# Building a routing list from two engines' tables in turn, with token numbers folded into one table, and a later turn of the second tile

## The diff under test

The tables that ScalarE makes now hold the token number: relu(token - token x |place - iota|) in place of relu(1 - |place - iota|). So the half-tile table AA of these eight items is used as it is, and the token numbers are multiplied into AA only for the ten items whose ONEB tables VectorE makes; the table RT is gone. TensorE takes the items in the order TAKEN, which mixes ScalarE's (0 to 7) with VectorE's (8 to 17). The first places of the experts (BASE) and their ends (END) are two views of one row ENDS that begins with a zero, so that the subtraction for BASE is left out; and the place within a half tile, with its sign turned (BB), comes from the unrounded sum in one operation ahead of AQ. NIOTA and NTOKEN are negated constants, made early in the program. In the expert part, TensorE turns the second tile between the two halves of the first tile's first layer, not ahead of it, without its one filler.

```diff
--- before.py
+++ after.py
@@ -159,7 +159,7 @@
                   for i, x in enumerate(s.split(":"))) for s in ORDER.split()]
 
 
-FILL = "kvr:0:0=3 kvr:0:1=1 logits:2=2 logits:3=3 rank=5 list=11 xt:0=10 xt:1=1"
+FILL = "kvr:0:0=3 kvr:0:1=1 logits:2=2 logits:3=3 rank=5 list=11 xt:0=10"
 
 
 def fillers():
@@ -168,6 +168,7 @@
 
 
 WKV_PARTS = 8
+TAKEN = (0, 1, 2, 3, 8, 9, 10, 11, 12, 4, 5, 13, 14, 15, 16, 17, 6, 7)
 WARM = 4
 TWICE = "2b"
 ON_ACT = "20 21 a3 b2 g2"
@@ -215,7 +216,7 @@
 
 def moe_jobs():
     out = [("b1",), ("rank",), ("list",)]
-    out += [("xt", 0), ("xt", 1), ("h", 0, 0), ("h", 0, 1), ("xt", 2)]
+    out += [("xt", 0), ("h", 0, 0), ("h", 0, 1), ("xt", 1), ("xt", 2)]
     for j in range(0, PAIRED, 2):
         out += [("h", j + 1, 0), ("h", j + 1, 1), ("h", j + 2, 0), ("h", j + 2, 1)]
         out += [("xt", j + 3), ("xt", j + 4), ("y", j), ("y", j + 1)]
@@ -482,9 +483,10 @@
 
         NC2 = 2 * TILES
         NACT = 8
-        NDVE = (NC2 - NACT + 1) // 2
+        NDVE = (NC2 - NACT) // 2
+        assert NACT == TILES - 1
         ONEB = rcarve(NC2 * 64).rearrange("p (i b) -> p i b", b=64)
-        RT, AA = (rcarve(NC2 * 2 * MT).rearrange("p (i a) -> p i a", a=2 * MT) for _ in range(2))
+        AA = rcarve(NC2 * 2 * MT).rearrange("p (i a) -> p i a", a=2 * MT)
 
         qat = {"q": 0, "k": 0}
 
@@ -496,9 +498,12 @@
 
         MK, TMP = (qcarve(2 * TILES * E)[0:T].rearrange("p (c e t) -> p c e t", c=2, e=E) for _ in range(2))
         M12, CUM, EXC, SF = (qcarve(TILES * E)[0:T] for _ in range(4))
-        IXF, DD, TE, END, BASE, SL, AQ, BB = (qcarve(NC2)[0:T] for _ in range(8))
+        IXF, DD, TE, ENDS, RAW, SL, AQ, BB = (qcarve(NC2)[0:T] for _ in range(8))
+        BASE, END = ENDS[:, 0:E], ENDS[:, 1:1 + E]
         TG = qcarve(NC2, "k")[0:T]
         HALF = qcarve(2 * MT, "k")[0:T]
+        NIOTA = qcarve(64, "k")[0:T]
+        NTOKEN = qcarve(TILES, "k")[0:T]
         EJC = qcarve(MT * E, "k")[0:T].rearrange("p (j e) -> p j e", e=E)
         EJ = qcarve(MT, "k")[0:T]
         GF = rcarve(TILES * E).rearrange("p (t e) -> p t e", e=E)
@@ -950,10 +955,11 @@
             act.wait_ge(bb_ready, 1)
             for i in range(NACT + 2):
                 if i < NACT:
-                    A(ONEB[:, i, :], const_("iota", T)[:, 0:64], ACT.Abs, bias=BB[:, i:i + 1], scale=-1.0).then_inc(apart_ready, 1)
+                    A(ONEB[:, i, :], const_("iota", T)[:, 0:64], ACT.Abs, bias=BB[:, i:i + 1]).then_inc(apart_ready, 1)
                 if i >= 2:
                     act.wait_ge(apart_ready, i - 1)
-                    A(ONEB[:, i - 2, :], ONEB[:, i - 2, :], ACT.Relu, bias=1.0, scale=-1.0).then_inc(table2_ready, 1)
+                    A(ONEB[:, i - 2, :], ONEB[:, i - 2, :], ACT.Relu, bias=const_("token", T)[:, i - 2:i - 1],
+                      scale=NTOKEN[:, i - 2:i - 1]).then_inc(table2_ready, 1)
 
             A(KB[:, NH:NH + 1], CH[:, 0:1], ACT.Gelu)
 
@@ -1021,6 +1027,8 @@
             half = HALF.rearrange("p (a j) -> p a j", a=2)
             for a in range(2):
                 ch.then(TS(half[:, a, :], const_("slot", T)[:, 0:MT], 64.0 * a, None, ALU.add))
+            ch.then(TS(NIOTA, const_("iota", T)[:, 0:64], -1.0, None, ALU.mult))
+            ch.then(TS(NTOKEN, const_("token", T), -1.0, None, ALU.mult))
             dve.wait_ge(loaded["tokb"], 16)
 
             def tok(t):
@@ -1246,6 +1254,7 @@
             iota = const_("iota", T)
             slot = const_("slot", T)
             ixf = IXF.rearrange("p (c t) -> p c t", c=2)
+            ch.then(dve.memset(ENDS[:, 0:1], 0.0))
             ch.step(CP(ixf, TIX[:, :, 0:2].rearrange("p t c -> p c t")))
             ch.step(TTR(MK, bc(iota[:, 0:E].unsqueeze(1).unsqueeze(3), [T, 2, E, TILES]), bc(ixf.unsqueeze(2), [T, 2, E, TILES]), ALU.is_equal))
             ch.step(TTR(M12, MK[:, 0], MK[:, 1], ALU.add))
@@ -1264,24 +1273,26 @@
             ch.step(TS(TE[:, 0:E], ps[0:T, T:T + E], 63.5, WHOLE, ALU.add, ALU.add))
             ch.step(TS(TE[:, 0:E], TE[:, 0:E], WHOLE, None, ALU.subtract))
             ch.step(dve.tensor_tensor_scan(END[:, 0:E], const_("ones", T)[:, 0:E], TE[:, 0:E], 0.0, ALU.mult, ALU.add))
-            ch.step(TTR(BASE[:, 0:E], END[:, 0:E], TE[:, 0:E], ALU.subtract))
             et = lambda x: x.rearrange("p (e t) -> p e t", e=E)
             freed(TTR(et(SF), et(ps[0:T, 0:TILES * E]), bc(BASE[:, 0:E].unsqueeze(2), [T, E, TILES]), ALU.add), ("rank",))
             taken(dve, ("rank",))
             ch.step(TTR(TMP, MK, bc(et(SF).unsqueeze(1), [T, 2, E, TILES]), ALU.mult))
             ch.step(RED(SL.rearrange("p (c t) -> p c t", c=2), TMP.rearrange("p c e t -> p c t e"), AX.X, ALU.add))
 
-            ch.step(TS(AQ, SL, -31.5, WHOLE64, ALU.add, ALU.add))
-            ch.step(TS(AQ, AQ, WHOLE64, None, ALU.subtract))
-            ch.step(TTR(BB, SL, AQ, ALU.subtract))
-            dve.sem_inc(bb_ready, 1)
-            ch.step(TTR(AA, bc(HALF.unsqueeze(1), [T, NC2, 2 * MT]), bc(AQ.unsqueeze(2), [T, NC2, 2 * MT]), ALU.is_equal))
-            for c in range(2):
-                i = slice(TILES * c, TILES * (c + 1))
-                TTR(RT[:, i, :], AA[:, i, :], bc(const_("token", T).unsqueeze(2), [T, TILES, 2 * MT]), ALU.mult).then_inc(rt_ready, 1)
+            ch.step(TS(RAW, SL, -31.5, WHOLE64, ALU.add, ALU.add))
+            STT(BB, RAW, WHOLE64, SL, ALU.subtract, ALU.subtract).then_inc(bb_ready, 1)
+            ch.step(TS(AQ, RAW, WHOLE64, None, ALU.subtract))
+            for lo, hi in ((0, NACT), (NACT, NC2)):
+                ins = TTR(AA[:, lo:hi, :], bc(HALF.unsqueeze(1), [T, hi - lo, 2 * MT]), bc(AQ[:, lo:hi].unsqueeze(2), [T, hi - lo, 2 * MT]), ALU.is_equal)
+                if lo == 0:
+                    ins.then_inc(rt_ready, 1)
+            ch.step(ins)
+            halves = AA[:, NACT + 1:NC2, :]
+            ch.then(TTR(AA[:, NACT, :], AA[:, NACT, :], bc(const_("token", T)[:, NACT:TILES], [T, 2 * MT]), ALU.mult))
+            ch.then(TTR(halves, halves, bc(const_("token", T).unsqueeze(2), [T, TILES, 2 * MT]), ALU.mult))
+            dve.wait_ge(bb_ready, 1)
             for i in range(NACT, NC2, NDVE):
-                n = min(NDVE, NC2 - i)
-                TTR(ONEB[:, i:i + n, :], bc(iota[:, 0:64].unsqueeze(1), [T, n, 64]), bc(BB[:, i:i + n].unsqueeze(2), [T, n, 64]),
+                TTR(ONEB[:, i:i + NDVE, :], bc(NIOTA.unsqueeze(1), [T, NDVE, 64]), bc(BB[:, i:i + NDVE].unsqueeze(2), [T, NDVE, 64]),
                     ALU.is_equal).then_inc(table_ready, 1)
 
             def weights(j):
@@ -1602,17 +1613,14 @@
             end(mm(ps[0:T, T:T + E], const_("ones", T), CUM.rearrange("p (e t) -> p e t", e=E)[:, :, TILES - 1], start=True, stop=True), ("rank",))
             ps = begin(("list",))
             keep_busy(ps, "list")
-            for i in range(NC2):
-                if i == 0:
-                    pe.wait_ge(rt_ready, 1)
-                if i == min(NACT, TILES):
-                    pe.wait_ge(rt_ready, 2)
+            pe.wait_ge(rt_ready, 1)
+            for n, i in enumerate(TAKEN):
                 if i < NACT:
                     pe.wait_ge(table2_ready, i + 1)
                 elif (i - NACT) % NDVE == 0:
                     pe.wait_ge(table_ready, (i - NACT) // NDVE + 1)
                 for a in range(2):
-                    ins = mm(ps[64 * a:64 * a + 64, 0:MT], ONEB[:, i, :], RT[:, i, MT * a:MT * (a + 1)], start=(i == 0), stop=(i == NC2 - 1))
+                    ins = mm(ps[64 * a:64 * a + 64, 0:MT], ONEB[:, i, :], AA[:, i, MT * a:MT * (a + 1)], start=(n == 0), stop=(n == NC2 - 1))
             end(ins, ("list",))
             for n, k in (("w1a", 1), ("w1b", 2), ("w2", 1)):
                 pe.wait_ge(loaded[n], 16 * k * E)
@@ -1627,7 +1635,7 @@
                 pe.transpose(ps[:, 0:128], XG[j % 3][:, 0:128], ident)
                 end(pe.transpose(ps[:, 128:256], XG[j % 3][:, 128:256], ident), ("xt", j))
 
-            def up(j, halves_first=False):
+            def up(j, halves_first=False, between=None):
                 taken(pe, ("xt", j))
                 if j == 0:
                     pe.wait_ge(index_ready, 1)
@@ -1656,6 +1664,8 @@
                     whole(False)
                 else:
                     whole(True)
+                    if between is not None:
+                        turn_tokens(between)
                     halves(False)
                 if j < FULL:
                     expert[j] = tile_expert(j)
@@ -1672,8 +1682,7 @@
 
             expert = {}
             turn_tokens(0)
-            turn_tokens(1)
-            up(0)
+            up(0, between=1)
             turn_tokens(2)
             n_used = used(pe)
```

## What the kernel has to compute

```python
xn2 = _layernorm(x, norm2_w, norm2_b).reshape(-1, C)
T = xn2.shape[0]
logits = xn2 @ w_gate
top_vals, top_idx = jax.lax.top_k(logits, TOPK)
gates = jax.nn.softmax(top_vals, axis=-1)
gates_full = jnp.zeros((T, E), xn2.dtype).at[jnp.arange(T)[:, None], top_idx].add(gates)

def body(acc, p):
    w1, bb1, w2, bb2, g = p
    h = jax.nn.gelu(xn2 @ w1 + bb1, approximate=False)
    return (acc + g[:, None] * (h @ w2 + bb2), None)
moe_out, _ = jax.lax.scan(body, jnp.zeros_like(xn2), (W1, b1, W2, b2, gates_full.T))
return x + moe_out.reshape(Bx, Nx, C)
```

## Baseline

| What | Value |
|---|---|
| time, median of 3 executions | 337.38 us (337.2 to 339.17) |
| profiled execution: its own time | 337.75 us |
| span of the profile | 335.9 us |
| mean granted TensorE clock | 0.972 of full speed |
| TensorE matmul busy (share of the span) | 300.7 us (90%) |
| VectorE busy | 197.4 us (59%) |
| ScalarE busy | 187.3 us (56%) |
| GpSimd busy | 83.9 us (25%) |
| chain that ended last: PE, DMA, issue, ACT | 48%, 16%, 12%, 9% of the span |

### One profiled run, no edit

One profiled execution on the slowest core, in us unless ns is written; L12 is line 12 of the kernel. 1 busy time (PEld: TensorE's weight loads), 2 busy tenths in 40 slices (PEclk: granted clock), 3 DMA queues, 4 the chain that ended last, 5 costly groups with the idle time before them and its releaser, 6 DMA issues.

```text
span 335.9 us, 7266 instructions
## 1 busy us (share of the span) xinstructions
PE 300.7 (90%) x2463; PEld 252.9 (75%) x2463; DVE 197.4 (59%) x527; ACT 187.3 (56%) x493; POOL 83.9 (25%) x88
## 2 busy tenths in 40 slices
PE   8896997889969999999999989888999999999930
PEld 5784776567749787668776878777999999999930
DVE  0742998899998554245656987784344434443240
ACT  1025462863995446687888987243755555555310
POOL 9620001102000211010100010114445456666332
PEclk9999999799987999999999999999999999999995
DMA  7991000000000099499212234232122333323222
GB/s 204 339 334 37 0 3 0 1 0 2 0 0 0 4 293 295 116 291 270 69 35 78 72 103 139 69 110 62 51 34 54 58 57 58 57 48 56 25 28 23
DMA packets 24113, 29.18 MB, mean 87 GB/s; under 512 B 6139, under 2 KB 19819, under 8 KB 24075
## 3 DMA queue, kind: packets, MB, share of 16 engines
q1 hardware_dynamic: 20186, 23.87, 24.0%
q0 software_dynamic: 3888, 4.81, 9.1%
HBM read 23.56 MB, written 5.11 MB: 85 GB/s over the span
## 4 chain that ended last, share of the span: by engine, by line
PE 48%; DMA 16%; issue 12%; ACT 9%; POOL 5%; DVE 4%; SPq 1%; DVEq 1%; POOLq 1%; ACTq 0%
DMA out<-ffn 13%; PE banks L1508 6%; PE banks L1392 5%; PE banks L1393 5%; PE banks L1398 4%; PE banks L1433 4%; PE banks L1475 4%; PE banks L1476 3%; POOL vs L714 3%; PE banks L1401 3%; PE banks L1564 2%; PE banks L1552 2%; ACT ht L794 2%; DMA patch<-in_xp 2%; PE banks L1448 1%
## 5 line engine op out<-in xcount | busy, mean ns | idle before, releaser
L692 POOL TENSOR_TENSOR rs<-va,consts 128x4 f32<-128x4 f32 (+3 forms) x16 | 15.7, 980 | 182.3 <-DVEq L1049 112.3
L975 ACT ACTIVATE ffn<-banks,ffn 128x128 f32<-128x128 f32 x120 | 33.1, 376 | 27.8 <-PE banks L1649 22.2
L724 POOL DMA_INDIRECT out<-ffn x20 | 32.7, 1634 | 37.9 <-DMA out<-ffn 25.8
L1669 PE MATMUL banks<-arena,ffn 128*128 x240 | 41.2, 327 | 0.0
L1669 PEld LDWEIGHTS banks<-arena,ffn 128*128 128x128 f32 x240 | 38.7, 190 | 0.4 <-issue 0.2
L714 POOL DMA_INDIRECT vs<-xh_scratch,ffn x21 | 21.2, 1010 | 18.6 <-issue 8.2
L1508 PE MATMUL banks<-rvw,ffn 128*128 128x192 f32 x108 | 21.7, 356 | 3.0 <-ACT ffn L875 3.0
L1508 PEld LDWEIGHTS banks<-rvw,ffn 128*128 128x128 f32 x108 | 20.1, 211 | 3.6 <-ACT ffn L875 3.6
L1341 DVE TENSOR_SCALAR kvrw<-patch,ffn 128x192 f32 x20 | 6.6, 330 | 26.0 <-DMA out<-ffn 15.3
L1433 PE MATMUL banks<-arena,patch 128*128 128x192 f32 x108 | 19.2, 329 | 1.2 <-DMA patch<-in_xp 1.2
L1433 PEld LDWEIGHTS banks<-arena,patch 128*128 128x128 f32 x108 | 17.9, 191 | 3.2 <-DMA patch<-in_xp 2.1
(11 more groups left out here) (235 smaller groups left out, 690.9 us busy)
## 6 DMA issues: line engine op xcount, KB each, us to landing
arena<-in_w SPq DMA_DIRECT2D x8, 576.0 KB, 8.0
patch<-in_xp SPq DMA_DIRECT2D x8, 384.0 KB, 6.5
arena<-in_w1a SPq DMA_DIRECT2D x8, 384.0 KB, 7.3
vs<-v_scratch SPq DMA_DIRECT2D x24, 114.8 KB
arena<-in_w1b SPq DMA_DIRECT2D x16, 96.0 KB, 6.6
out<-h SPq DMA_DIRECT2D x1, 864.0 KB, 4.3
ffn<-in_kfw SPq DMA_DIRECT2D x1, 768.0 KB, 8.0
patch<-in_b SPq DMA_DIRECT2D x1, 768.0 KB, 5.4
```

Source lines behind the costliest of these rows:

```text
L724: pool.indirect_dma_start(out[:, :], bass.IndirectOffsetOnAxis(ap=IS[:, j:j + 1], axis=0), YG[j % 2], None, compute_op=ALU.add).then_inc(s ...
L975: ins = A(HST[j % 2][:, 128 * m:128 * (m + 1)], ps[:, 128 * (m % 3):128 * (m % 3 + 1)], ACT.Gelu, bias=BIAS[j % 4][:, m:m + 1])
L1669: ins = mm(ps[:, 0:C], HST[j % 2][:, 128 * k:128 * (k + 1)], W2[:, bass.ds(e, 1), C * k:C * (k + 1)], start=(k == 0), stop=(k == HB - 1))
```

## Expected

The prediction took the routing chain of short waits, then scatters waiting for one another, as the bound. List 0.85 us and earlier first layer 0.45 sum to 1.3, less about 0.1: 337.4 becomes 336.2 us, range 335.0 to 337.4.

## On the chip

The kernel now needs 0.62% more time.

| What | Before | After |
|---|---|---|
| time, median of 20 executions each | 336.77 us | 338.34 us |
| ratio after to before | | 1.0062, 95% interval 1.0038 to 1.0086 |
| profiled execution: its own time | 337.75 us | 336.6 us |
| span of that profile | 335.9 us | 334.5 us |
| VectorE's first read of the token counts to the list's first read | 7.44 us (220.32 to 227.76) | 7.35 us (218.10 to 225.45) |

By the ratio the change made the kernel slower by 0.62%, about 2.1 us (the two medians lie 1.57 us apart); 336.2 us was forecast, 1.2 us under the 337.4 us of three executions. The two spans alone would say the opposite: in the profiled execution of the changed kernel everything up to the last logits, which the change hardly touches, ended 2.2 us earlier (the matmul on EXC starts at 217.37, not 219.60).

What follows compares the result with a forecast made beforehand.

Steps and rivals of the forecast that it cites:

- added small operations: Small operations that the change adds: a cost of about 0.1 us, taken off the sum of 1.3 us.
- an earlier first scatter: Mixture-of-experts setup: every microsecond by which the first scatter starts earlier should reach the end; nothing else in the change can.
- The list was to gain 0.85 us: List in the routing stage: TensorE's last table pieces end at 226.85 against 227.73, a gain of about 0.85 us.
- The steps taken out ahead of it: Routing chain: BASE's subtraction, 0.24 us and 0.03 to the next start, and one rounding step ahead of ScalarE's tables, about 0.2.
- TensorE's reading to become the limit: List: fourteen tables remain from about 224.9, at 34 ns a piece 1.9 us, limiting the gain to about 0.85, not 1.8.
- 500 columns at 0.45 us less: VectorE's tables: multiplying about 500 columns by token numbers in place of 900 takes 0.45 us less.
- The earlier first layer: Tile 0's first layer starts 0.7 us earlier, gives back about 0.25 for the turn; VectorE's next weight copy follows about 0.45 earlier.
- The chain of scatters: From the first scatter on, the chain of waits runs through scatters that wait for one another, while TensorE ends some 15 us early.
- every scatter at about 3.5 us: Scatters in the expert part: each takes about 3.5 us from issue to landing.
- strongest way to a slower time: Shifted gathers collide with scatters, each of twenty takes 0.2 us more, ending near 340.2 us; over 1% slower had chance 0.05.

## Looking back

### Why the prediction was wrong

**The main cause of the slower time is a term that the prediction's sum did not have: where VectorE's expert part stands in its instruction stream.** The sum put 0.1 us on added small operations and held that nothing but an earlier first scatter could reach the end. The change puts three more VectorE instructions ahead of that part. VectorE then idles 1.24 us instead of 0.88 ahead of the first gating multiply; the first scatter falls 0.2 us later against VectorE's weight copies; the second scatter takes GpSimd 1.81 us to issue instead of 1.57, and it lands after 4.90 us instead of in time, so that the third starts 5.69 us behind it and not 4.48. Each later scatter waits for the one before, so the 1.2 us reach the end. Three one-column memsets at the top of the unchanged kernel, which compute nothing that is used, brought the same 1.24 us, a second scatter that landed after 5.11 us and 5.91 us to the third, and a ratio of 1.0039 (1.0003 to 1.0075). The change with its three extra operations moved to GpSimd had 0.88 and 4.57 us again. Its ratio was 1.0014 (0.9977 to 1.0051) where the change had 1.0062 (1.0038 to 1.0086); these overlap, so it is the traces, and not the times, that show the return.

**The list was to gain 0.85 us; it gained 0.1 at most.** The steps taken out ahead of it gained what was put on them: from VectorE's read of the counts to ScalarE's first table it takes 2.13 us instead of 2.68. But the prediction took ScalarE's tables to cost what they did before and expected TensorE's reading to become the limit. ScalarE's second step now takes scale and bias from memory and lasts 0.43 us instead of 0.24. Eight tables in turn then end later, and TensorE waits for ScalarE still: 7.35 us from VectorE's read of the counts to its read of the list, against 7.44 before; the three traces with the new list show 7.35 to 7.38, the four with the old one 7.31 to 7.44. With constants in that step, all 18 half-tile tables multiplied by VectorE and the rest of the change kept, it was 0.24 again, and the list took 6.97 us, with TensorE's reading and VectorE's tables as its limit; so the term left out was the price of the new operands, and doing without them is worth 0.38 us. That is a gain of 0.3 to 0.5 over the old list. The rest up to 0.85 isn't shown by a run: there VectorE multiplied all 900 columns again, and the prediction had put 500 columns at 0.45 us less.
The Trainium skill, "ScalarE: Activation LUTs", section "What ACT_TABLE_LOAD costs", gives about 93 ns for each pointer operand of an activation; for two of them that would be 0.19 us by estimate, and the trace agrees (0.43 against 0.24).

**The earlier first layer was to gain 0.45 us; its mechanism is right, and its size came from one unusual trace.** The layer starts 0.05 us behind the copy of its tokens instead of 0.71, and VectorE's wait for it fell from 2.04 to 1.67 us. But the 0.71, on which the term rests, was long because the second tile's gather landed late in that execution: TensorE waited 0.96 us for it, and 0.59 in the second trace of the same kernel, where the layer starts 0.34 us behind the copy. From the first gather to that weight copy it takes 7.89 to 7.95 us in the four traces with the later turn, and 7.98, 7.98, 8.00 and 8.31 in the four without, the 8.31 being the trace that the prediction read. So the step is worth about 0.1 us. With the later turn alone the kernel ran at a ratio of 0.9993 (0.9956 to 1.0030).

**The chain of scatters was right; that only the first scatter's start could matter was not.** Scatters that wait for one another do carry a delay to the end. But the first scatter came 24.20 us behind the read of the counts in the changed kernel, and 24.49 and 24.12 us in the two traces of the kernel before, so the loss arose behind it. The prediction took every scatter at about 3.5 us, though the trace before has one of 4.60. It named as its strongest way to a slower time that shifted gathers make all of twenty scatters 0.2 us slower; it was one scatter, by 1.2 us. (TensorE ends 13.6 us ahead of the end, not some 15; nothing hangs on that.)

**What links the place in the stream to the late landing is in part only argued.** When GpSimd's issue of the second scatter takes 1.77 to 1.83 us, VectorE's weight copy begins 1.12 to 1.18 us after that issue; in the runs with 1.57 us it begins 1.28 to 1.52 us after it. With constants in ScalarE's second step the kernel had the 1.24 us stall, but its second scatter followed the first 0.13 us sooner than in the changed kernel (4.31 against 4.44) and landed in time (copy 1.28 us behind the issue, 4.49 to the third scatter). So the stall alone does not make the landing late.
The Trainium skill, "SBUF — State Buffer", section "SBUF: two separate sides", says that while VectorE copies fp32 data within SBUF, GpSimd can't write the descriptors of its own transfers; the longer issue agrees with that, though it is 0.24 us longer and the landing 1.2 to 1.5 us later.
A packet of an instruction queue (q8, 16 KB) also lies at that place, 2.3 to 2.5 us behind the second scatter's issue in the three traces with a late landing and 2.9 to 3.2 in the five without. The other scatters of the eight traces speak for this packet and against the longer issue. An issue took 1.74 us or more 29 times, and after 26 of them the next scatter started within 5.0 us; only the three named were late. A packet of that queue started 2.1 to 2.5 us behind a scatter's issue seven times, and all seven scatters landed after 4.2 to 5.1 us, four of them with an issue of 1.57 to 1.71 us; no other landing on the chains that ended last took over 3.9 us. The kernel before has both cases side by side, its fourth scatter with a long issue and in time, its fifth with a short one and late (GpSimd's timeline, then the landing from the chain that ended last):

```profile
258.20 1.76 POOL L724 DMA_INDIRECT out<-ffn  x1 [2.82 <-DMA out<-ffn]
...
262.88 1.62 POOL L724 DMA_INDIRECT out<-ffn  x1 [0.30 <-issue]
```

```profile
262.88 4.60 DMA out<-ffn
```

No run moved the packet by itself, and why three instructions bring it closer to the second scatter is not shown.

**What remains.** In the first trace of each kernel the first scatter comes 0.3 us earlier behind the read of the counts and the tail lasts 1.1 longer, a loss of 0.8 us, less than the 2.1 measured. The changed kernel had a mean clock below 0.9665 in 15 of 19 executions and the kernel before in 17 of 33 and 11 of 22; over all kernels it is 38 of 53 with the three instructions more and 42 of 86 without. Executions below that clock took 1.2 to 2.1 us longer in the mean, in the kernel before and in the changed one, so by estimate the difference in frequency would add 0.3 to 0.5 us. Whether the change makes the lower clock more frequent is not settled. With constants in ScalarE's second step the kernel had its second scatter in time in the trace and still ran at 1.0029 (0.9998 to 1.0060), with 8 of 10 executions below that clock; so the late scatter need not be all of the loss.

### What to carry to other kernels

Price an operation by its form, not by its name: the same activation cost 0.24 us with constants and 0.43 with scale and bias from memory, and eight of them ate the gain of a reordered list. In a chain in which transfers wait for one another, a few instructions more on an engine that isn't the limit can shift what runs beside one transfer by some tenths of a microsecond and cost a whole one; when a change loses time in a stage that it doesn't touch, pad the old kernel's stream by as many instructions, and take them off the new one's, before blaming the change itself. Read a gap that is to be won in a second trace before it goes into a sum: 0.71 us in one was 0.34 in the next. With executions that spread over 5 us, two traces are compared stage by stage, each from its own beginning, and never by their spans.

### What the hardware showed that was not expected

Three instructions with nothing to do, some 240 us ahead, lengthened one later wait of VectorE from 0.88 to 1.24 us. Near it lies a packet of the other instruction queue (q14): it starts 0.1 to 0.5 us ahead of the first scatter's issue in the four kernels with three instructions more, and from 0.1 ahead to 0.2 behind in the others. But it starts over 0.6 us after the wait has ended (at 241.91, and the wait ends at 241.25, in the changed kernel), and no packet of either instruction queue lies within the wait in any of the eight traces. So what VectorE waits for there stays open.

TensorE's clock falls to its lower level, 1.2 GHz, in the routing stage of some executions. In the trace of the kernel with three memsets (stretch, us, busy us of each engine, granted clock, DMA share, GB/s):

```profile
210.00:215.00 5.00, 5.00 (x22) 4.88 (x21) 2.04 (x14) 0.80 (x2) 0.00 (x0) 0.50 0.27 71
215.00:220.00 5.00, 5.00 (x19) 5.00 (x18) 2.52 (x14) 0.21 (x1) 1.33 (x5) 0.50 0.05 4
```

In the 5 us ahead of these TensorE was busy for 3.63 us. Both traces of the kernel before show 1.00 there; in the first, TensorE was busy for 3.64 us between 210 and 215 us and the clock did not fall. In the trace with the memsets it takes 3.82 us from VectorE's reading of the chosen experts to its reading of the counts, and 2.34 us in the kernel before. With the later turn alone, whose code up to that place is that of the kernel before, it shows as well (3.83 us), so the list's code isn't what brings it about.
